# Bonus term centred by a matrix product in the bank of the centred outputs

## The diff under test

The values are no longer centred. VectorE multiplies the bonus sum with the plain values; TensorE multiplies that product with the same centring matrix, in the bank of the centred outputs, ahead of their own product, which adds to it. ScalarE copies the finished sum out of the bank and squares it from there; before, VectorE added the bonus on its way out of the bank and ScalarE squared the copy in SBUF. The use "vc" of bank 5, its copy, the tile `v_c` and the addition `y_out` are gone. As `xx` shares the memory of `bonus` and `v_sb` is read later than before, two waits are new.

```diff
--- before.py
+++ after.py
@@ -34,7 +34,7 @@
     ["at", "+k1", "m0", "mlp0"],
     ["out", "+v0", "m1", "mlp1"],
     ["xa", "mix1", "v", "mix4", "g"],
-    ["maa", "mix3", "k", "decay1", "vc", "y"],
+    ["maa", "mix3", "k", "decay1", "y"],
     ["rstd", "+mix0", "+r", "+decay2", "+bonus", "+yc", "+var"],
     ["+mix2", "wo", "xc", "fk", "fr", "fv"],
 ]
@@ -164,7 +164,6 @@
         part_hi, part_lo = sb("part_hi", [P, H, T], f32r), sb("part_lo", [P, H, T], f32r)
         gate = sb("gate", [P, H, T])
         ew = gate[:, :, :].rearrange("p h (b l) -> p h b l", l=L)
-        v_c = sb("v_c", [P, H * T])
         ruk, bonus = sb("ruk", [P, H, T]), sb("bonus", [P, H * T])
         xx = bonus[:, :].rearrange("p (h t) -> p h t", h=H)
         yc = sb("yc", [P, H, T])
@@ -249,7 +248,7 @@
         mixed_done = sem("mixed_done")
         w_done, tg_done, ruk_done = sem("w_done"), sem("tg_done"), sem("ruk_done")
         s0_done, state_done, rs_done = sem("s0_done"), sem("state_done"), sem("rs_done")
-        sq_done, newton_done, gwide_done = sem("sq_done"), sem("newton_done"), sem("gwide_done")
+        newton_done, gwide_done = sem("newton_done"), sem("gwide_done")
         z2_done, z_done = sem("z2_done"), sem("z_done")
         l1_const = sem("l1_const")
 
@@ -590,10 +589,11 @@
                 pe.wait_ge(mixed_done, g * MAA + MIX_ORDER.index(f) + 1)
                 project_T(use, w, mixed[f], g)
 
-            def v_centred(g):
-                taken(pe, "v", g)
-                room(pe, "vc", g)
-                filled(mm(psum("vc")[:, :], centre[:, :], v_sb[:, :], start=True, stop=True), "vc")
+            def bonus_centred(g):
+
+                taken(pe, "bonus", g)
+                room(pe, "yc", g)
+                mm(psum("yc")[:, :], centre[:, :], bonus[:, :], start=True, stop=False)
 
             def bonus_sum(g):
                 pe.wait_ge(ruk_done, g + 1)
@@ -614,12 +614,11 @@
 
             def y_centred(g):
                 taken(pe, "y", g)
-                room(pe, "yc", g)
                 filled(mm(psum("yc")[:, :], to_heads[:, :], y_rows[:, :, :].rearrange("p h t -> p (h t)"),
-                          start=True, stop=True), "yc")
+                          start=False, stop=True), "yc")
 
             def variance(g):
-                pe.wait_ge(sq_done, g + 1)
+                taken(pe, "yc", g)
                 room(pe, "var", g)
                 n = P // S
                 for t in range(TT):
@@ -748,7 +747,6 @@
                 if b:
                     if not a: hold(8, 1)
                     bonus_sum(g1)
-                    v_centred(g1)
                 if a:
                     turn_norm(g0)
                 if c:
@@ -771,6 +769,7 @@
                     mlp_down(0, g0, range(FC // 2))
                 if b:
                     if not a: hold(8, 1)
+                    bonus_centred(g1)
                     y_centred(g1)
                 if a:
                     mlp_down(0, g0, range(FC // 2, FC))
@@ -913,6 +912,8 @@
                    ew[:, :, :, 0:L - 1].rearrange("p h b l -> p (h b) l"), ACT.Exp, scale=-1.0).then_inc(w_done, 1)
 
             def keep(use, dst, g):
+                if use == "v" and not first(g):
+                    taken(act, "bonus", g - 1)
                 full(act, use, g)
                 freed(fn(dst, psum(use)[:, :], ACT.Copy), use)
 
@@ -921,9 +922,10 @@
                 act.wait_ge(w_done, g + 1)
                 fn(gate[:, :, :], psum("g")[:, :], ACT.Tanh, scale=0.5).then_inc(tg_done, 1)
 
-            def y_square(g):
-                taken(act, "yc", g)
-                fn(sq[:, :, :], yc[:, :, :], ACT.Square).then_inc(sq_done, 1)
+            def y_keep(g):
+                full(act, "yc", g)
+                fn(yc[:, :, :], psum("yc")[:, :], ACT.Copy)
+                freed(fn(sq[:, :, :], psum("yc")[:, :], ACT.Square), "yc")
 
             def relu_square(g):
                 full(act, "fk", g)
@@ -1020,8 +1022,6 @@
                     k_out(0, n0)
                 if a:
                     rms_norm(g0)
-                if b:
-                    keep("vc", v_c[:, :], g1)
                 if a:
                     norm_T(g0)
                 if n:
@@ -1037,7 +1037,7 @@
                 if a:
                     exp_table()
                 if b:
-                    y_square(g1)
+                    y_keep(g1)
                     gate_tanh(g1)
                 if a:
                     ln_norm(0, x1[:, par, :, :], xh, g0)
@@ -1297,6 +1297,8 @@
                 return stt(seqs(dst[:, h, :]), d[:, h, :, :], cols[:, col, h:h + 1], x[:, h, :, 1:L + 1], mult, add)
 
             def maa_in(g):
+                if not first(g):
+                    full(dve, "yc", g - 1)
                 for h in range(H):
                     last = lerp(xx, xa, sx, MAAX, h)
                 last.then_inc(xx_done, 1)
@@ -1321,9 +1323,8 @@
                 last.then_inc(ruk_done, 1)
 
             def bonus_out(g):
-                taken(dve, "vc", g)
                 full(dve, "bonus", g)
-                freed(tt(bonus[:, :], psum("bonus")[:, :], v_c[:, :], mult), "bonus")
+                freed(tt(bonus[:, :], psum("bonus")[:, :], v_sb[:, :], mult), "bonus")
 
             def scan(t, g):
 
@@ -1341,11 +1342,6 @@
                 states = kv[:, t, :, :].rearrange("p a l -> p (a l)")
                 nc.vector.tensor_tensor_scan(states, w_sh[:, :, :, :].rearrange("p h b l -> p (h b l)"), states,
                                              0.0, mult, add).then_inc(state_done, 1)
-
-            def y_out(g):
-                full(dve, "yc", g)
-                taken(dve, "bonus", g)
-                freed(tt(yc[:, :, :].rearrange("p h t -> p (h t)"), psum("yc")[:, :], bonus[:, :], add), "yc")
 
             def var_out(g):
                 full(dve, "var", g)
@@ -1471,7 +1467,6 @@
                 if b:
                     bonus_out(g1)
                     mix_m(4, g1)
-                    y_out(g1)
                 if c:
                     out(g2)
                 if a:
```

## The program it belongs to

```python
def step(s, inp):
    k_l, v_l, w_l, r_l = inp
    a = k_l[..., :, None] * v_l[..., None, :]
    out = jnp.einsum('bhs,bhst->bht', r_l, faaaa * a + s)
    s_new = a + w_l[..., None] * s
    return (s_new, out)
...
y = outs.transpose(1, 0, 2, 3)
gm = jnp.mean(y, axis=-1, keepdims=True)
gv = jnp.mean((y - gm) ** 2, axis=-1, keepdims=True)
y = ((y - gm) * jax.lax.rsqrt(gv + EPS)).reshape(B, L, C) * gn_w + gn_b
x = x + y * g @ Wo.T
```

## Where the time went without the edit

| | before |
|---|---|
| time, median of 3 runs | 608.68 us (607.13 to 612.21) |
| the profiled execution | 613.04 us, of it a span of 611.1 us |
| granted TensorE clock, mean | 0.946 of full speed |
| PE busy | 537.3 us, 88% |
| PE weight loads busy | 445.9 us, 73% |
| VectorE (DVE) busy | 410.3 us, 67% |
| ScalarE (ACT) busy | 271.1 us, 44% |
| GpSimd (POOL) busy | 304.7 us, 50% |
| the chain that ended last | PE 45%, POOL 16%, DVE 15%, issue 10%, DMA 6%, ACT 4% |

### Profiler output for the unedited kernel

One profiled execution on the slowest core, in us unless ns is written; L12 is line 12 of the kernel. 1 busy time (PEld: TensorE's weight loads), 2 busy tenths in 40 slices (PEclk: granted clock), 3 DMA queues, 4 the chain that ended last, 5 costly groups with the idle time before them and its releaser, 6 DMA issues.

```text
span 611.1 us, 13758 instructions
## 1 busy us (share of the span) xinstructions
PE 537.3 (88%) x5528; PEld 445.9 (73%) x5528; DVE 410.3 (67%) x715; ACT 271.1 (44%) x530; POOL 304.7 (50%) x276
## 2 busy tenths in 40 slices
PE   5798789987999799979999799979998978988876
PEld 5687668766878587767887687868876756877675
DVE  3413455957597759784896759775878598548852
ACT  4237334534555464635554455446463634432012
POOL 4010137732794089705783379318850587138610
PEclk9989969998999799997999899979899997999899
DMA  8801006100600150021402060115001320023000
GB/s 289 304 11 53 1 4 145 53 1 1 140 1 27 52 118 20 0 77 38 99 0 77 0 137 0 39 40 127 13 1 35 73 67 1 19 52 87 1 18 18
DMA packets 21034, 34.22 MB, mean 56 GB/s; under 512 B 2816, under 2 KB 17408, under 8 KB 20864
## 3 DMA queue, kind: packets, MB, share of 16 engines
q1 hardware_dynamic: 20336, 33.21, 20.2%
q10 hardware_dynamic: 656, 0.43, 0.2%
HBM read 14.79 MB, written 2.10 MB: 28 GB/s over the span
## 4 chain that ended last, share of the span: by engine, by line
PE 45%; POOL 16%; DVE 15%; issue 10%; DMA 6%; ACT 4%; SPq 1%; POOLq 1%; ACTq 0%; DVEq 0%
PE quad L528 9%; POOL kv L1137 9%; PE bank L365 5%; DMA kv<-v_sb 4%; POOL kv L1116 4%; PE bank L384 4%; DVE raw_max L1222 4%; DVE kv L1342 3%; PE quad L473 3%; PE quad L517 3%; PE bank L559 2%; PE quad L485 2%; PE bank L609 2%; PE quad L420 2%; PE quad L429 1%
## 5 line engine op out<-in xcount | busy, mean ns | idle before, releaser
L1342 DVE TENSOR_TENSOR_SCAN kv<-w_sh,kv 128x512 f32<-128x512 f32 x64 | 119.6, 1889 | 3.3 <-POOL kv L1116 2.2
L1137 POOL TENSOR_TENSOR kv<-r,kv 128x512 f32<-128x512 f32 x64 | 102.8, 1619 | 23.5 <-DVE kv L1342 23.5
L1122 POOL TENSOR_TENSOR kv<-kv,xa 128x512 f32<-128x512 f32 x32 | 37.1, 1183 | 88.8 <-DVE kv L1307 88.8
L528 PE MATMUL quad<-w,prob_T 128*128 128x256 f32 x256 | 60.2, 384 | 0.0
L528 PEld LDWEIGHTS quad<-w,prob_T 128*128 128x128 f32 x256 | 47.4, 190 | 14.7 <-issue 9.2
L831 ACT ACTIVATE prob_T<-quad,mask_col 128x1024 f32<-128x1024 f32 x32 | 33.9, 1110 | 31.0 <-PE quad L473 31.0
L1116 POOL TENSOR_TENSOR kv<-k,kv 128x504 f32<-128x504 f32 x32 | 44.8, 1421 | 0.0
L1099 POOL TENSOR_TENSOR vare<-mv,eps 128x2 f32<-128x2 f32 x16 | 3.2, 200 | 83.4 <-DVE mv L1281 83.4
L1222 DVE TENSOR_REDUCE raw_max<-quad 128x8 f32<-128x1024 f32 x32 | 37.7, 1219 | 4.3 <-PE quad L450 4.3
L882 ACT ACTIVATE prob_T<-quad,b 128x256 f32<-128x256 f32 x64 | 26.9, 471 | 22.7 <-PE quad L517 22.7
L1307 DVE SCALAR_TENSOR_TENSOR kv<-bank,cols,sx 128x256 f32<-128x256 f32 x64 | 25.8, 477 | 16.4 <-PE bank L559 16.4
(11 more groups left out here) (205 smaller groups left out, 1341.9 us busy)
## 6 DMA issues: line engine op xcount, KB each, us to landing
kv<-v_sb SPq DMA_DIRECT2D x64, 255.5 KB, 4.9
h_T<-in_h_T SPq DMA_DIRECT2D x8, 512.0 KB, 4.9
x_tok<-in_x SPq DMA_DIRECT2D x8, 256.0 KB, 3.6
out<-o SPq DMA_DIRECT2D x8, 256.0 KB, 2.2
mask_i<-in_mask SPq DMA_DIRECT2D x8, 128.0 KB, 3.8
w<-in_w SPq DMA_DIRECT2D x1, 1024.0 KB, 10.4
kv<-in_sel SPq DMA_DIRECT2D x1, 512.0 KB, 8.3
rows<-in_rows ACTq DMA_DIRECT2D x1, 384.0 KB, 5.2
```

The lines of the kernel that those rows point to most:

```text
L528: last = mm(psum(f"mlp{t}")[:, 0:C], hid[:, k, t * P:(t + 1) * P], w2[:, k, :], start=k == 0, stop=k == FC - 1)
L1122: tt(m, m, xa[:, :, :, 1:L + 1].rearrange("p h b l -> p (h b) l"), add).then_inc(mixed_done, 1)
L1137: tt(states, r1[:, :, :, :].rearrange("p h b l -> p (h b) l"), states, mult).then_inc(rs_done, 1)
L1342: nc.vector.tensor_tensor_scan(states, w_sh[:, :, :, :].rearrange("p h b l -> p (h b l)"), states, 0.0, mult, add).then_inc(state_done, 1)
```

## Forecast, written ahead of the run

TensorE's own queue was taken to bound each stage's end. +6.0 us in seven stages, +0.6 in the last and 0.86 back made +5.8; a little off for slack gave 614.0 us, range 609.5 to 617.0.

## Timing with the edit

The edit cost 1.1% of the run time.

The kernel became slower: 618.69 us median of 5 executions (612.12 to 621.38) against 610.26 us (607.13 to 612.79) for the kernel before, a ratio of 1.0114 with a 95% interval of 1.0064 to 1.0163. Run again beside the kernel before, the same kernel gave 621.64 us against 611.51 and a ratio of 1.0166 (1.0121 to 1.0212). Ratios, and the mean spans and clocks further on, leave out a slow execution, one over 1.5% above the fastest of its kernel: one of the five here, one of six of the kernel with the product added, one of twelve of the filled kernel after.

The account below looks back on a forecast made before the run.

Parts of the forecast that it names:

- The end of a stage is bound by TensorE's own order: End of each stage: after the head sum's second half, the chain runs on TensorE without a gap to the next scores.
- The moved product costs its 0.86 us in each of seven stages, +6.0 us: Gapless stage end: the centring-matrix product, moved between four down-product chunks and the centred outputs, costs 0.86 us; seven stages, +6.0.
- the forecast sum: Whole kernel: +6.0 us in seven stages, +0.6 in the last, 0.86 back in one stage; together +5.8 us.
- The last stage loses 0.6 us: Last stage, behind eight filler products: most of the 0.86 us shows, less about 0.1 for the handover saved: +0.6.
- Addition out, copy in: worth nothing where products hide them: Stage end: VectorE's 0.69 us addition lay beside 1.73 us of products; ScalarE's copy stays 0.60 us, way to variance hidden.
- 0.86 us comes back in one stage whose chain held the old centring: Middle of one stage: the old centring of the values leaves the chain there, giving back 0.86 us.
- A little off for slack that the chain doesn't show: Whole kernel: a little, of no stated size, taken off the +5.8 us for slack not seen in the chain.
- The strongest way to the other side: Stage middle: less work there and freed VectorE start each head sum a microsecond earlier than the moved product costs; about 606 us.

## Afterwards

### Why the prediction was right in its direction and too low in its size

The main cause of the loss: the product of the centring matrix, 0.86 us, was moved from a place where TensorE's time is free into one where TensorE is busy without a gap and ends last. Added there alone to the kernel before, it made 619.89 us, 1.0121 times before; taken out of the kernel after, whose output then lacks the bonus, it left 612.78 us, 1.0033 times before. The forecast was 614.0 us, in a range of 609.5 to 617.0; measured were 618.69 against 610.26 for the kernel before.

- **The end of a stage is bound by TensorE's own order.** Right. From the head sum's second half to the next scores TensorE was busy for 11.39 of 11.39 us before, and for 12.20 of 12.20 us with the moved product.
- **The moved product costs its 0.86 us in each of seven stages, +6.0 us.** Right. The stretch grew by 0.8 us. With the clock held up in both kernels by 56 small filler products at the head of each full stage, the spans stood 6.4 us apart, where the forecast sum was 5.8.
- **The last stage loses 0.6 us.** The sign was right, the size half: from head sum to variance it went from 4.36 to 4.67 us, +0.3. The centring of the outputs began 0.75 us later after the head sum (2.54 us in place of 1.79), but from there to the variance it was 0.44 us shorter (2.13 in place of 2.57): the handover saved more than the 0.1 us put down for it.
- **Addition out, copy in: worth nothing where products hide them.** Right. The kernel after without the moved product has all of that part of the change. Its mean span was 611.2 us at a mean clock of 0.9465, and a straight line of span against mean clock through 52 executions of the kernel before gives 611.1 us there.
- **0.86 us comes back in one stage whose chain held the old centring.** Not shown. Both traces of the kernel before have that centring on the chain in the same stage, at 443.15 and 442.75 us. But the kernel after without the moved product, which has lost it too, lay 0.1 us above the line and not 0.86 below it. So no gain shows; as single executions scatter by 1.1 us about the line and the rest of the change may cost something, it isn't ruled out either.
- **A little off for slack that the chain doesn't show.** Wrong. With the clock held up, in a stage where it was full throughout, the stretch from the copied values to the head sum took 36.52 us after and 36.49 before, though TensorE had 0.68 us less to do in it.
- **The strongest way to the other side, an earlier head sum through a shorter middle and a freer VectorE, about 606 us.** It didn't come, by the same two lengths. VectorE's addition was taken out of a time in which it waited: it stood idle 3.35 us before it, and stands idle 5.33 us there now.

The step that failed is one the sum left out: it took every duration at the clock of one profile, and put nothing down for a clock that differs between executions and between kernels. Mean clocks of the kernel before alone lie between 0.943 and 0.957, and its span falls by 5.1 us for each 0.01. The median execution of the kernel after had a clock of 0.945 where before has 0.9504 on average; by that line this is 2.7 us. Over all ten compared executions of after the mean is 0.9437, which makes it 3.4 us of the 8.4 between the mean spans; the two filled kernels, at 0.981 both, leave 2.0 for it.

A smaller part of the miss is the number that the sum was added to. The forecast started from 608.68 us, the median of three executions; the median of five is 610.26, 1.6 us more. Together with the product's 5 to 6.4 us, 608.68 + 1.6 + 2.7 gives an estimate of 618.0 to 619.4 us, above the range of 609.5 to 617.0; measured were 618.69. The parts are not known better than to a microsecond or two. The kernel with the product added alone was 7.6 us longer than before at the same mean clock of 0.9506, more than the product's part is put at here.

The clock falls mostly at the head of a stage, where TensorE waits again and again for VectorE: that stretch took 15.93 us at full clock, 17.53 at 0.90, and 19.5 at 0.74, while the busy times of VectorE and ScalarE in it stayed the same. Keeping TensorE busy there with filler products brought it to 16.4 us and the kernel before from 610.4 to 602.24 us. The Trainium skill says in "TensorE: Matmul & The Clock Gate", Part 1, that "the default state is throttled, and activity releases the throttle"; the traces agree for the most part, with a clock of 1.00 in the gapless ends of five stages in each of the four profiles of before and after, and 0.74 to 0.90 in most heads. In the filled kernel after one gapless end, the first, stood at 0.88: 13.85 us in place of 12.20. There the clock fell at 122.2 us, and from 119 to 122 us TensorE had been busy for 0.84 of 3.00 us.

What stays open is why the kernel after has more half-clock time on average. It has not always: one profile of after had some 44 us of it and another 65, before 54 twice. The longer end is not shown to be the reason. With the moved product left out, and the end as short as before, the mean clock was still down, 0.9465 over twelve executions; with the product added to the kernel before, and the end as long as after, it was 0.9506 over five, 0.935 to 0.938 in two of them and 0.957 to 0.963 in the other three. Filler products show that most of the half-clock time lies in the heads: with them it fell from some 54 us to 17 and 20 us. With only ten executions of after, its mean clock is itself not well known.

### What to carry to other kernels

Moving an operation has two prices, that of the place it leaves and that of the place it goes to. Count the same product at each place by the chain there. Here, in a stretch whose chain other engines held, it was worth nothing (36.49 and 36.52 us with and without 0.68 us of TensorE's work), and in TensorE's gapless stretch nearly its whole duration (0.8 of 0.86 us), times the stages. The addition that left brought nothing, as VectorE had been waiting ahead of it. A range for a kernel whose clock goes up and down needs a term for it, and a start that doesn't rest on three executions: take span and mean clock of several executions of the kernel before, and compare kernels at an equal clock, or with the clock held up in both, before a single pair of profiles is believed. Here such a pair showed the slower kernel 1.0 us ahead. The mean clock is no full account either: two kernels at 0.9504 and 0.9506 stood 7.6 us apart, more than their work explains.

### What the runs showed of the hardware

The half-clock time came in pieces of 3.4 to 13.7 us, and the same kernel had from 0 to 10.2 us of it in the same stretch of different stages and executions. In one execution TensorE was busy for 1.94 of 4.00 us and its clock then fell to half for 10 us; in another, at the same place of the stage and after the same 1.94 of 4.00 us, it stayed full. 56 small products in the head of each full stage, whose results nothing uses, made the kernel before 1.4% faster (602.24 us against 610.38).
